# Folding weights of a later attention at the border of two stages, and loading the second unit's weights in the first loop

**Profiler page.** The page is one execution under the profiler, slowest core; times in us unless marked ns, Lnnn a source line. Parts: engine busy times, 40 slices in busy tenths (PEclk is TensorE's granted clock), DMA queues, the critical chain, the costliest instruction groups (busy, mean ns, idle before and its releaser), DMA issues.

```text
span 442.7 us, 6852 instructions; the slowest of 8 cores (434.8 to 442.7 us)
## 1 busy us (share of the span) xinstructions
PE 385.8 (87%) x2217; PEld 315.1 (71%) x2217; DVE 326.9 (74%) x824; ACT 265.7 (60%) x619; POOL 158.5 (36%) x191
## 2 busy tenths in 40 slices
PE   3996699962866999999999999889998898999993
PEld 1484587842755878877777777667797787899882
DVE  0687568597878999978778879889857676674752
ACT  1326977387374866877758676876524675685700
POOL 1440010325684335545454423443325000016851
PEclk9987555565776888999999999999999999999999
DMA  6962302066144334253332325236560032082001
GB/s 180 313 197 74 121 1 95 4 201 225 50 146 151 128 98 143 65 174 97 95 100 94 117 74 187 101 95 200 181 179 17 33 118 74 4 286 96 1 1 47
DMA packets 22099, 50.52 MB, mean 114 GB/s; under 512 B 3664, under 2 KB 5248, under 8 KB 22016
## 3 DMA queue, kind: packets, MB, share of 16 engines
q1 hardware_dynamic: 22064, 50.08, 35.4%
HBM read 49.50 MB, written 0.52 MB: 113 GB/s over the span
## 4 chain that ended last, share of the span: by engine, by line
PE 49%; DVE 17%; issue 10%; ACT 8%; POOL 7%; DMA 5%; SPq 2%; POOLq 0%; ACTq 0%; DVEq 0%
PE at_pq_ps L1124 5%; PE at_pkv_ps L1151 4%; PE ff_f_ps L1949 4%; PE at_o_ps L1225 4%; PE ff_s_ps L1949 3%; PE ff_pT_ps L1949 3%; PE at_s_ps L1197 3%; PE ff_m_ps L2009 2%; PE ff_f_ps L2009 2%; DVE at_xq L123 2%; DMA sh_raw<-in_wo 2%; PE s_pT_ps L481 2%; DMA sh_raw<-in_w_self 2%; PE at_pT_ps L1214 2%; PE s_s_ps L559 2%
## 5 line engine op out<-in xcount | busy, mean ns | idle before, releaser
L274 POOL TENSOR_TENSOR sh_w_kv<-sh_raw,sh_w_kv 128x512 fp32r<-128x512 f32 (+1 forms) x48 | 64.2, 1354 | 20.5 <-ACT sh_w_kv L252 20.3
L1124 PE MATMUL at_pq_ps<-sh_w_q,at_xq 128*128 128x512 f32 x128 | 37.7, 444 | 9.0 <-DVE at_xq L123 8.5
L1324 ACT ACTIVATE at_e<-at_s_ps,at_nmax 128x256 f32<-128x256 f32 x64 | 29.7, 484 | 12.4 <-DVE at_nmax L1557 12.4
L1124 PEld LDWEIGHTS at_pq_ps<-sh_w_q,at_xq 128*128 128x128 f32 x128 | 26.4, 216 | 14.6 <-DVE at_xq L123 8.9
L1197 PEld LDWEIGHTS at_s_ps<-at_k_f,at_q_f 128*128 128x128 f32 x128 | 25.1, 198 | 11.3 <-issue 8.5
L1197 PE MATMUL at_s_ps<-at_k_f,at_q_f 128*128 128x256 f32 x128 | 31.9, 394 | 1.3 <-ACT at_e L1324 1.3
L1225 PE MATMUL at_o_ps<-at_pT,at_v_f 128*128 128x512 f32 x64 | 30.9, 606 | 0.0
L1146 PE MATMUL at_pkv_ps<-sh_w_kv,at_xq 128*128 128x256 f32 x128 | 20.7, 326 | 9.9 <-DVE at_kn L1548 9.9
L274 DVE TENSOR_TENSOR sh_w_q<-sh_raw,sh_w_q 128x512 fp32r<-128x512 f32 x24 | 26.4, 1118 | 2.7 <-ACT sh_w_q L252 2.7
L1146 PEld LDWEIGHTS at_pkv_ps<-sh_w_kv,at_xq 128*128 128x128 f32 x128 | 19.6, 236 | 12.1 <-DVE at_kn L1548 11.8
L1831 POOL TENSOR_TENSOR ff_att<-sh_xn,ff_att 128x512 fp32r<-128x512 f32 x4 | 5.5, 1376 | 59.7 <-ACT ff_att L2115 59.7
(11 more groups left out here) (308 smaller groups left out, 1081.5 us busy)
## 6 DMA issues: line engine op xcount, KB each, us to landing
sh_raw<-in_w_self SPq DMA_DIRECT2D x16, 512.0 KB, 7.0
sh_raw<-in_w_cross SPq DMA_DIRECT2D x16, 512.0 KB, 3.5
sh_raw<-in_wproj SPq DMA_DIRECT2D x16, 512.0 KB, 3.8
sh_raw<-in_w_gu SPq DMA_DIRECT2D x16, 512.0 KB, 4.2
sh_raw<-in_w_down SPq DMA_DIRECT2D x8, 512.0 KB, 5.5
sh_raw<-in_wqk SPq DMA_DIRECT2D x4, 512.0 KB, 3.8
sh_raw<-in_wkv SPq DMA_DIRECT2D x4, 256.0 KB, 6.9
sh_raw<-in_wq SPq DMA_DIRECT2D x4, 256.0 KB, 6.6
```

Source lines behind the costliest of these rows:

```text
L274: if scale is not None else ops.tensor_tensor(lo, src, f32(hi), ALU.subtract))
L1124: last = nc.tensor.matmul(pq_ps[j][:, :], xq8[:, 3 * kind, k, j * P:(j + 1) * P], w[:, d % 2, k, :], start=(k == 0 and y == 0), stop=(k == ...
L1324: last = nc.scalar.activation(e[u][:, i, :], s_ps[:, i, :], ACT.Exp, bias=nmax[u][:, i:i + 1], accum_out=den[u][:, i:i + 1])
```

**Timings so far.**

- time before, median of 3: 443.77 us (442.42 to 444.18)
- the profiled execution: 444.47 us, span of its slowest core 442.7 us
- mean granted clock of the eight cores: 0.876 to 0.915
- busy over the span: PE 385.8, PEld 315.1, DVE 326.9, ACT 265.7, POOL 158.5 us
- 60 to 80 us (loop of the first attention): PE 19.99, DVE 15.80, ACT 14.43, POOL 0.77 us; granted clock 0.50
- 90 to 100 us (border): PE 5.22, DVE 8.84, ACT 8.29, POOL 3.04 us; clock 0.68
- 100 to 110 us (border): PE 2.58, DVE 8.07, ACT 7.78, POOL 6.55 us; clock 0.50
- 110 to 120 us: PE 8.57, DVE 7.91, ACT 4.09, POOL 5.50 us; clock 0.72

**Reference program.**

```python
def attn(x, cond, Wq, bq, Wkv, bkv, Wp, bp):          # first attention: 16 heads of 32
    q = x @ Wq + bq; k, v = split(cond @ Wkv + bkv)
    q, k, v = int8_fake_quant(q / sqrt(32)), int8_fake_quant(k), int8_fake_quant(v, over_tokens)
    p = unsigned_fake_quant(softmax(q @ k.T))
    return (p @ v) @ Wp + bp

def xattn(x, cond, ...):                               # second: 8 groups x 2 heads of 128
    xq = fp8(layernorm(x) / in_scale)                  # one scale vector each for q, k, v, qx
    core = gqa(LN(xq @ wq), LN(xq @ wk), xq @ wv)      # units 0 to 3, a pair of groups each
    cross = gqa(LN(xq @ wqx), LN(kx), vx)              # units 4 to 7; kx, vx = cond @ w_kv_x
    return fp8(concat(core, cross) / smooth) @ wproj * scale

def ffn(x, ...):                                       # third attention inside
    attn = causal_attention(rmsnorm(x) * ln1_w, Wq, Wk, Wv) @ Wo.T
    mod = 0.1 * tanh(attn @ A)
    h = rmsnorm(x) * ln2_w
    gate = silu(h @ W_in.T + mod * (h @ A) @ B)
    return x + (gate * (h @ W_up.T)) @ W_down.T

x = layernorm(x + attn(x)); x = layernorm(x + xattn(x)); x = layernorm(x + ffn(x))
```

**Modification.**

`wo` and `wv`, the weights of the two folds, no longer lie in raw slots 4 to 7: `wo` takes the place of `k_part` and `wv` the places of `cT` and `k_f`, once those have been read. `fold_o` runs in steps 2 to 6 instead of 4 to 11, `fold_v` behind the output projection instead of in steps 13 to 18, into the banks of `pT_ps`. The second unit's weights (s = 4 to 7) are loaded as soon as the value projections are done. ScalarE makes the high parts of s = 2 and 3 in the last step and around `copy_o(1)`, and GpSimd the low parts of s = 4, 5 and 6 ahead of the inverse deviations; VectorE takes over those of s = 3. `vm_f` is scaled by ScalarE between the first four and the last four `scale_x`, and split by GpSimd in the sixth round of the second attention's loop.

```diff
@@ -298,13 +298,16 @@
-        wo, wv = by_block(W.raw[:, KB:KB + 2, :]), by_block(W.raw[:, KB + 2:KB + 4, :])
         a4, a_f = m.sb("a4", [P, KB, RANK]), m.sb("a_f", [P, KB, RANK])
-        oa, vm_f = m.sb("oa", [P, KB, HPB, RANK]), m.sb("vm_f", [P, KB, HEADS1 * RANK])
-        cT = m.sb("cT", [P, KB, KEYS])
+        oa = m.sb("oa", [P, KB, HPB, RANK])
+        wv = m.sb("wv", [P, KB, D])
+        wv_flat = wv[:, :, :].rearrange("p k n -> p (k n)")
+        cT = wv_flat[:, 0:KB * KEYS].rearrange("p (k t) -> p k t", k=KB)
         bk, bv = m.sb("bk", [P, D]), m.sb("bv", [P, KB])
         bq, bp = m.sb("bq", [P, D]), m.sb("bp", [P, D])
-        k_f, k_part = m.sb("k_f", [P, 2, D]), m.sb("k_part", [P, 2, HEADS1, 2, HD1], F32R)
+        k_f = wv_flat[:, KB * KEYS:KB * KEYS + 2 * D].rearrange("p (j d) -> p j d", j=2)
+        k_part = m.sb("k_part", [P, 2, HEADS1, 2, HD1], F32R)
+        wo = f32(k_part[:, :, :, :, :].rearrange("p j h a d -> p (j h a d)")).rearrange("p (k n) -> p k n", n=D)
         k_am, k_s, k_r = (m.sb(n, [P, 2, HEADS1]) for n in ("k_am", "k_s", "k_r"))
@@ -347,7 +350,7 @@
         oa_ps = y_ps[1][:, 0:KB * RANK].rearrange("p (f r) -> p f r", r=RANK)
-        vm_ps = [t[:, :].rearrange("p (i c) -> p i c", i=2) for t in (y_ps[1], o_ps[0])]
+        vm_ps = [t.rearrange("p (i c) -> p i c", i=2) for t in v_ps]
@@ -378,10 +381,9 @@
         WEIGH_AT = {6: (0, 1), 7: (2, 3), 8: (4, 5), 9: (6,)} | {v + 3: (v,) for v in range(7, STEPS)}
-        FOLD_O_AT = {4: (0,), 5: (1,), 6: (2,), 8: (3,), 9: (4,), 10: (5, 6), 11: (7,)}
-        FOLD_V_AT = {13: (0,), 14: (1,), 15: (2, 3), 16: (4,), 17: (5, 6), 18: (7,)}
+        FOLD_O_AT = {2: (0,), 3: (1, 2), 4: (3, 4), 5: (5, 6), 6: (7,)}
         HIGH_AT = {8: ((0, 0), (0, 1)), 13: ((1, 0),), 15: ((1, 1),)}
-        LOW_WP_AT = {4: (0,), 6: (1,), 11: (2,), 12: (3,)}
+        LOW_WP_AT = {5: (0,), 7: (1,), 11: (2,), 12: (3,)}
         LOW_AT = {9: (0, 0), 10: (0, 1), 16: (1, 0)}
@@ -408,15 +410,15 @@
                 W.load(sp, s)
+            load(a4[:, :, :], A["a4"], a_in)
+            sp.wait_ge(kT_done[1], 2)
+            load(wo, A["wo4"], wo_in)
             sp.wait_ge(v_done, KB)
-            load(a4[:, :, :], A["a4"], a_in)
-            load(wo, A["wo4"], wo_in)
-            load(wv, A["wv4"], wv_in)
+            for s in range(KB, RAWS):
+                W.load(sp, s)
+            load(wv[:, :, :], A["wv4"], wv_in)
             sp.wait_ge(wp_split, KB)
             for s in range(2, KB):
-                W.load(sp, s)
-            sp.wait_ge(vm_done, KB)
-            for s in range(KB, RAWS):
                 W.load(sp, s)
@@ -459,8 +461,10 @@
-            for i in range(KB - 1):
-                split_folded(KB + i, vm_w, vm_f, i)
+            pool.wait_ge(W.q_ready, KB)
+            for s in range(KB, KB + 2):
+                W.split_low(pool, nc.gpsimd, s, 0)
+            W.split_low_scaled(pool, KB + 2)
             for t in range(TILES):
@@ -635,14 +639,14 @@
                     transpose_o(0)
-                for n in FOLD_V_AT.get(s, ()):
-                    fold_v(n)
                 if s == 15:
...
             project_out(1)
+            for n in range(2 * KB):
+                fold_v(n)
@@ -722,8 +726,8 @@
                     negate_v()
-                if 3 <= s < 3 + KB:
-                    high_wp(s - 3)
+                if 4 <= s < 4 + KB:
+                    high_wp(s - 4)
                 if s == 5:
@@ -731,22 +735,23 @@
                     copy_o(0)
-            act.wait_ge(W.consts_ready, 2)
+                if s == STEPS - 1:
+                    act.wait_ge(W.consts_ready, 2)
+                    act.wait_ge(W.kv_hi_ready, 2)
+                    for half in range(2):
+                        W.split_high(act, 2, half)
+            for half in range(2):
+                W.split_high(act, 3, half)
+            W.split_high(act, KB, 0)
             copy_o(1)
-
-            act.wait_ge(W.kv_hi_ready, 2)
-            for s in range(2, KB):
-                for half in range(2):
-                    W.split_high(act, s, half)
-
-            act.wait_ge(q_proj, TILES)
-            for s in range(KB, 2 * KB):
+            W.scale_raw(act, KB, 0)
+            W.split_high(act, KB + 1, 0)
+            W.scale_raw(act, KB + 1, 0)
+            for s in range(KB + 2, 2 * KB):
                 W.split_high(act, s, 0)
...
                 W.split_high(act, s, 1)
-            for s in range(KB, KB + 2):
-                W.scale_raw(act, s, 0)
@@ -905,19 +910,6 @@
                                             ).then_inc(cols_ready, 1)
-
-            def split_last_folded():
-                i = KB - 1
-                dve.wait_ge(f_scaled, 2 * KB)
-                own(nc.vector.tensor_copy(vm_w[0][:, i, :], vm_f[:, i, :]))
-                own.settle()
-                nc.vector.tensor_tensor(vm_w[1][:, i, :], vm_f[:, i, :], f32(vm_w[0][:, i, :]), ALU.subtract).then_inc(f_split, 1)
-
-            def scale_folded(i):
-
-                dve.wait_ge(vm_done, i // 2 * 2 + 2)
-                nc.vector.tensor_scalar(vm_f[:, i, :], vm_ps[i // 2][:, i % 2, :], W.ln[:, 0, i:i + 1], None, ALU.mult
-                                        ).then_inc(f_scaled, 1)
@@ -950,7 +942,7 @@
                     W.split_low(dve, nc.vector, *LOW_AT[s])
-                if s == 12:
+                if s == 9:
                     dve.wait_ge(oa_zero, 1)
@@ -994,28 +986,25 @@
-            scale_folded(0)
-            scale_folded(1)
+            W.split_low(dve, nc.vector, 1, 1)
+            W.split_low(dve, nc.vector, 2, 0)
             divide(1)
-            scale_folded(2)
-            scale_folded(3)
-            split_last_folded()
+            W.split_low(dve, nc.vector, 2, 1)
             split_o(1)
-            W.split_low(dve, nc.vector, 1, 1)
+            W.split_low(dve, nc.vector, 3, 0)
             add_residual(0)
             moments(0)
-            W.split_low(dve, nc.vector, 2, 0)
+            W.split_low(dve, nc.vector, 3, 1)
             normalise(0, 0)
...
             moments(1)
-            W.split_low(dve, nc.vector, 2, 1)
             normalise(0, 1)
...
             normalise(1, 1)
-        return xn_ready, x1_ready, y_sum
-
-
-def second_attention(nc, block, sems, left, A, W, M, ident, x1, x2, affine, finished, recycled, causal):
+        return (xn_ready, x1_ready, y_sum, vm_done), vm_ps
+
+
+def second_attention(nc, block, sems, left, A, W, M, ident, x1, x2, affine, folded, vm_ps, finished, recycled, causal):
@@ -1080,7 +1069,9 @@
         o_ve_ready, o_rs_ready, x2_ready = (m.sem(n) for n in ("o_ve_ready", "o_rs_ready", "x2_ready"))
-        xn_ready, x1_ready, y_sum = left
+        xn_ready, x1_ready, y_sum, vm_done = left
+        vm_w, (vm_scaled, vm_high, vm_split) = folded[0], (m.sem(n) for n in ("vm_scaled", "vm_high", "vm_split"))
+        vm_f = M.xn[:, :, :].rearrange("p j (i c) -> p (j i) c", i=2)
@@ -1158,6 +1149,8 @@
                         pe.wait_ge(q_normed[j], d + 1)
+                    if d == 0:
+                        pe.wait_ge(vm_scaled, KB)
                     wait(pe, pT_ready, GP * (d - SHARE) + 1)
@@ -1369,11 +1362,22 @@
                     weights_high(s, half)
-                if W.prescaled(s, half) and (s, half) not in ((KB, 0), (KB + 1, 0)):
+                if s >= 2 * KB and W.prescaled(s, half):
                     W.scale_raw(act, s, half)
...
-            for i in range(HALVES):
+            def scale_folded(i):
+                act.wait_ge(vm_done, i + 1)
+                nc.scalar.mul(vm_f[:, i, :], vm_ps[i // 2][:, i % 2, :], W.ln[:, 0, i:i + 1]).then_inc(vm_scaled, 1)
+
+            for i in range(4):
                 scale_x(i)
+            act.wait_ge(xT_done, KB)
+            for i in range(KB):
+                scale_folded(i)
+            for i in range(4, HALVES):
+                scale_x(i)
+            for s in range(KB, 2 * KB):
+                W.scale_raw(act, s, 1)
             for n in range(UNITS + 3):
@@ -1437,12 +1441,7 @@
-            pool.wait_ge(W.q_ready, KB)
-            for s in range(KB, 2 * KB):
-                if W.prescaled(s, 0):
-                    W.split_low(pool, nc.gpsimd, s, 0)
-                else:
-                    W.split_low_scaled(pool, s)
+            W.split_low_scaled(pool, 2 * KB - 1)
             deviation_q(0, 0)
@@ -1473,6 +1472,14 @@
                                             pattern=[[-1, P]], channel_multiplier=1).then_inc(causal_ready, 1)
+                if n == PAIRS + 1:
+                    pool.wait_ge(vm_scaled, KB)
+                    for i in range(KB):
+                        nc.gpsimd.tensor_copy(vm_w[0][:, i, :], vm_f[:, i, :]).then_inc(vm_high, 1)
+                    for i in range(KB):
+                        pool.wait_ge(vm_high, i + 1)
+                        nc.gpsimd.tensor_tensor(vm_w[1][:, i, :], vm_f[:, i, :], f32(vm_w[0][:, i, :]), ALU.subtract
+                                                ).then_inc(vm_split, 1)
```

(12 more changed lines are left out.)

**Predicted.** The prediction took TensorE at half clock to bound the first attention's loop. It summed 4 + 2 + 3.5 - 1.5 - 1 = 7 us saved, from 443.8 to 436.8 us, 8 in 10 between 431 and 442.5 us.

**Effect.** New time over old: 0.9772, so faster.

The changed kernel takes 433.06 us (median of 4 runs, 432.67 to 434.08), the kernel before 443.38 us on the same chip (442.42 to 444.18). The ratio is 0.9772, with a 95% interval of 0.9744 to 0.9799: 10.3 us faster. In the profiled executions, one of each kernel, the spans of the eight cores went from between 434.8 and 442.7 us to between 426.8 and 430.9 us: the slowest core gained 11.8 us, and the cores lie closer together.

The account below looks back on a forecast made before the run.

Parts of the forecast that it names:

- the largest term, that of the loop: First attention's main loop: moving the value folds out and loading output weights earlier saves 4 us, including the wait.
- the wait for the first fold's weights: First attention's loop: TensorE stands 2.80 us at the first output-weight fold; the earlier load removes this, within the 4 us.
- The idea that only a part comes back: First attention's loop: of about 7.5 us of value folds taken off, most beyond the 4 us saved turns into gaps.
- Scaling right behind the transposes: Border to the second attention: with the second unit's weights in place earlier, scaling follows the transposes directly, about 2 us sooner.
- the quantisation without GpSimd's splits beside it: Border: GpSimd's splits no longer run beside the quantisation; two rounds fall from 5.8 to about 2.2 us, 3.5 us saved.
- The price of the order on GpSimd: Before the transposes: GpSimd splits three slots ahead of the inverse deviations and folds may outlast idle time, about 1.5 us lost.
- The later loss of 1 us: After the border: folded-weight splits on GpSimd and the second loop's waits for weights give back about 1 us.
- The feared case: GpSimd and ScalarE queue delays normalisation 4 us, half-clock folds precede transposes, loop stays latency-paced: about 447 us; slower overall 0.06.

**Why the prediction was right, and what it sized wrongly.**

The forecast was a gain of 7 us, to 436.8 us, with a range of 431 to 442.5 us; 10.3 us were gained (433.06 us). The direction and both places were right; the largest term, that of the loop, was too small. The stretches below are medians over the eight cores of one execution of each kernel.

**The main cause.** The kernel before let TensorE pace the loop of the first attention at half clock (busy 19.99 of 20 us, granted clock 0.50), so every fold in that loop cost time. At the border the quantisation ran beside GpSimd's weight splits and, on five of the eight cores, behind a wait for the second unit's weights (8.25 us on the slowest). Both were taken away, and each holds roughly half of the gain. With the folds as changed, but the second unit loaded late again and its parts made again at the border by ScalarE and GpSimd, the kernel took 0.9893 of the time before (4.7 us faster, with a 95% interval of 2.8 to 6.7 us); the border's part brings it to 0.9772 (5.4 us more).

**The loop: right in kind, too small.** The prediction took 4 us for the loop with the wait for the first fold's weights, out of 7.5 us of value folds and 2.80 us of wait; most of the rest was to become gaps. From the fifth score on, the loop with its tail (the stretch from the last score to the end of the output projection) became 7.0 us shorter. What the prediction left out of the sum was that five of the eight folds of the output weights also stood in steps 8 to 11, in the same full stretch. With the folds of the output weights alone put back, the stretch from the eighth to the last score went from 16.7 to 18.8 us on every core, the tail grew by 0.9 us, and the kernel became 2.6 us slower (the 95% intervals of the two times overlap a little, the stretches don't). With only the value folds left out, the kernel before reached the end of the output projection 4.9 us sooner from the eighth score, and was 2.9 us faster in all. The idea that only a part comes back held. From the eighth to the last score seven folds of about 1 us each left, and 3.4 us came back, about half; for the tail this can't be said, as its gain is mostly that of the clock (below). In the changed loop VectorE (3.93 of 4 us) and then ScalarE (4.00 of 4) are nearly full; TensorE waits 0.91 us for ScalarE's copy at the end of the loop, where ScalarE makes weight parts that the change put ahead of that copy.

**Within the loop's part, the tail hangs on the clock, for which the prediction had no term.** Of the 7.0 us, 0.8 us lie between the fifth and the eighth score, and 3.4 us between the eighth and the last score, where the clock was at 0.50 on all cores of the kernel before, and these are the work removed. The 2.8 us from the last score to the end of the output projection are mixed. In the kernel before, the clock came back at another time on each core: on cores 1, 4 and 5 it was at 1.00 from 84 us on, and they took 14.1 to 14.3 us for this tail; the other five were still between 0.50 and 0.66 from 84 to 88 us and took 16.4 to 17.2 us. In the changed kernel it is at 1.00 on every core from 84 us on, and the tail takes 13.5 to 14.5 us on all. So most of the tail's gain goes with a clock that is back on every core and not on three: where it was back in time in the kernel before, the tail took only about 0.5 us more than after, although six value folds stood in it. All five kernels without value folds in the loop took 12.8 to 14.6 us for the tail (medians), beside 16.5 us before, so it belongs to the change, but what brings the clock back was not isolated.

**The wait for the first fold: taken from one core.** The 2.80 us were read on the slowest core. On four of the eight cores there was no such wait at all, and where it was below 1.3 us it cost nothing up to the eighth score (13.0 us from the fifth score with it and without it); the 2.80 us cost 1.1 us (14.06 against 13.00 us). What gave the rest back was not read.

**The border: right in both parts, with a third left out.** Scaling right behind the transposes was priced at 2 us, the quantisation without GpSimd's splits beside it at 3.5 us. The stretch from the transposes to the first query projection was 9.80 us before and is 4.87 us, 4.9 us less. With only GpSimd's splits moved back to the border it was 8.20 us, 3.3 us more than in the changed kernel; with the late load and ScalarE's order of before on top 10.47 us, another 2.3 us. In the first of these runs VectorE's widening, on which the price was built, took only 0.80 us beside the splits; its conversion from bf16 to f16 took 1.24 to 1.34 us beside them and 0.29 us without, and two pieces of the normalisation 2.94 us together instead of 1.38 us. The chain through the load was read on the slowest core and holds on five of the eight. On cores 0, 5 and 6 the load was not on the chain, and the stretch still took 9.6 to 9.9 us: there VectorE made low parts of slot 3 between the normalisation and the quantisation (1.89 us for two pieces on core 0). The change moved these ahead of the border; the sum had no term for them, and no run moved them alone. That the two prices, 5.5 us together, came out so close to 4.9 us is in part luck. The Trainium skill, "SBUF — State Buffer", section "Who interferes with whom", calls the port pair that VectorE's two-port operations and GpSimd share an exclusive lock; the rows agree with it in kind, 0.49 us becoming up to 1.45 us for the widening in the kernel before.

**The price of the order on GpSimd: a little more than forecast.** 1.5 us were put down for splits ahead of the inverse deviations and folds that outlast the idle time. The stretch from the output projection to the transposes grew by 2.2 us (4.12 to 6.36 us). All of it is the splits: with them behind the inverse deviations it was 3.62 us. The value folds cost nothing there. On the slowest core they ran at full clock, in 3.68 us, and left 2.85 us of idle time behind them. In time the order of the change did better, 0.9772 of the time before against 0.9831 with the splits behind the inverse deviations, but the two 95% intervals overlap. The two stretches of the border account for 0.6 us of it. Another 1.4 us go with a second fall of the granted clock between about 330 and 344 us, which six of the eight cores had in that run and one in the changed kernel; that the order caused this isn't shown.

**The later loss of 1 us did not come.** It was to come from the later splits on GpSimd and waits for weights in the second attention. From the first transpose of the queries to the end the median core took 320.37 us before and 320.33 us after, though GpSimd now splits the folded weights in the sixth round.

**What the sum could not see: the slowest core.** The terms were read from one core, and the metric is the slowest of eight. Two stretches differed between the cores before and hardly do after: the one from the transposes to the query projection took 9.6 to 11.6 us and takes 4.9 us on all cores, and the tail of the loop took 14.1 to 17.2 us and takes 13.5 to 14.5 us. The spread of the spans shrank from 7.9 to 4.1 us, and the slowest core gained 11.8 us (core 7 before, core 4 after). Of these, 8.8 us lie between the first score and the end of the output projection and 2.9 us between there and the query projection. Another 1.1 us lie ahead of the first score and are not shown to be work of the change; 1.1 us were lost behind the query projection, where the slowest core of the changed kernel is the one with the second fall of the clock.

The feared case, 447 us through a long serial queue on GpSimd and ScalarE, was seen in its first part only, with 2.2 us instead of 4, while the loop was not paced by its own latency as that case had it.

**What to carry to other kernels.**

Where one engine is full for a whole stretch, price all that the change takes out of that stretch, not the item that its name points to: here two kinds of folds left it, one worth 2.9 us and the other about 2.6 us of the whole. A load that is asked for at the last moment can cost the slowest core more than the median one: here the stretch that waits for it took 9.2 to 12.7 us over the cores when it was late, and 4.9 us on all when it was early. Read such a wait on all cores before pricing it; on three of eight it was not on the chain at all. And when weight preparation is moved off a busy border, look at which short operation then queues behind it on the same engine; here it was the inverse deviation, for 2.2 us.

**What the runs showed of the hardware.**

The granted clock did not follow TensorE's busy share in the loop. In the kernel before core 7 was busy 4.00 of 4 us in nearly every window from 60 to 88 us at 0.50:

```profile
80.00:84.00 4.00, 4.00 (x29) 3.48 (x27) 1.59 (x4) 1.37 (x2) 2.19 (x4) 0.50 0.01 4
84.00:88.00 4.00, 4.00 (x20) 3.60 (x20) 2.70 (x5) 0.00 (x0) 1.16 (x2) 0.50 0.10 7
88.00:92.00 4.00, 4.00 (x15) 3.27 (x14) 3.11 (x8) 3.68 (x8) 0.00 (x0) 0.73 0.78 254
```

while core 4 of the same execution had 0.74 from 76 to 80 us already, as busy as core 7, and needed 14.1 us from the last score to the end of the output projection where core 7 needed 16.9 us:

```profile
76.00:80.00 4.00, 4.00 (x39) 3.74 (x38) 1.54 (x5) 1.37 (x2) 2.19 (x4) 0.74 0.01 4
...
84.00:88.00 4.00, 1.90 (x9) 1.20 (x7) 3.42 (x9) 2.54 (x5) 1.61 (x2) 1.00 0.65 243
```

On core 4 of the changed kernel, with TensorE busy 3.25 of 4 us, the clock was 0.76 from 64 to 68 us, and 0.50 again from 72 to 76 us. From 84 to 88 us it was 1.00 on all eight cores of the changed kernel and on three of the kernel before. When the clock comes back differs by core; why isn't settled by these runs.
